# Biased attention: projections of a slot grouped, VectorE's and GpSimd's softmax steps reordered

## Time and profile before

| | |
|---|---|
| time, median of 3 runs | 1973.82 us (1971.61 to 1975.83) |
| profiled execution | 1984.4 us, span 1982.6 us |
| TensorE matmul (PE) busy | 1848.7 us, 93% |
| weight load (PEld) busy | 1353.0 us, 68% |
| VectorE (DVE) busy | 1248.0 us, 63% |
| ScalarE (ACT) busy | 885.0 us, 45% |
| GpSimd (POOL) busy | 660.9 us, 33% |
| granted TensorE clock, mean | 0.981 of full speed |

### The profile page before, as it was taken

The page is one execution under the profiler, slowest core; times in us unless marked ns, Lnnn a source line. Parts: engine busy times, 40 slices in busy tenths (PEclk is TensorE's granted clock), DMA queues, the critical chain, the costliest instruction groups (busy, mean ns, idle before and its releaser), DMA issues. The chain is left out here.

```text
span 1982.6 us, 49580 instructions
## 1 busy us (share of the span) xinstructions
PE 1848.7 (93%) x20002; PEld 1353.0 (68%) x20002; DVE 1248.0 (63%) x2875; ACT 885.0 (45%) x1690; POOL 660.9 (33%) x763
## 2 busy tenths in 40 slices
PE   5899999989999999999999999868898999999987
PEld 2566666668888888888566677546666777777742
DVE  5667767637666666665452222246777777777767
ACT  1433444445555555555422223245563444444434
POOL 1111111113333333332315400266513444444536
PEclk8999999999999999999999999889999999999989
DMA  8000000000000000000100112111100000000001
GB/s 297 1 2 0 0 0 0 1 1 1 1 0 0 0 0 0 0 0 1 75 13 23 33 59 88 55 50 32 22 8 3 2 3 2 2 3 2 3 12 32
DMA packets 31366, 40.94 MB, mean 21 GB/s; under 512 B 5225, under 2 KB 25501, under 8 KB 30708
## 3 DMA queue, kind: packets, MB, share of 16 engines
q1 hardware_dynamic: 27124, 31.98, 4.9%
q0 software_dynamic: 4096, 6.83, 1.5%
HBM read 28.31 MB, written 12.06 MB: 20 GB/s over the span
## 5 line engine op out<-in xcount | busy, mean ns | idle before, releaser
L154 POOL TENSOR_TENSOR rstd<-var_eps,minus_half 128x2 f32<-128x2 f32 (+1 forms) x116 | 92.6, 798 | 373.0 <-DVE var_eps L148 370.8
L1049 POOL TENSOR_TENSOR xa_probs<-xa_probs,xa_total 128x512 f32<-128x512 f32 x128 | 133.0, 1039 | 196.4 <-DVE xa_total L1090 191.7
L1095 DVE TENSOR_REDUCE xa_top<-ps 128x4 f32<-128x512 f32 x128 | 88.1, 688 | 129.5 <-PE ps L914 128.3
L1010 ACT ACTIVATE xa_probs<-xa_probs 128x512 f32<-128x512 f32 x128 | 80.8, 631 | 157.2 <-DVE xa_probs L1098 157.2
L903 PEld LDWEIGHTS ps<-xa_kvT,pack_latent 128*128 128x128 f32 x512 | 97.6, 192 | 66.2 <-issue 43.8
L374 PE MATMUL ps<-la_h2T,pack_moe 128*128 128x512 f32 x256 | 130.0, 616 | 6.0 <-ACT la_hid L573 6.0
L914 PE MATMUL ps<-xa_kvT,xa_qT 128*128 128x128 f32 x1024 | 135.2, 275 | 0.0
L930 PE MATMUL ps<-xa_probsT,xa_kv 128*128 128x512 f32 x256 | 133.2, 602 | 1.9 <-ACT xa_attnT L1019 1.8
L2382 PE MATMUL ps<-ba_inT,pack_latent 128*64 128x128 f32 x1920 | 130.6, 279 | 3.9 <-DVEq L1763 1.2
L903 PE MATMUL ps<-xa_kvT,pack_latent 128*128 128x256 f32 x512 | 132.1, 383 | 1.4 <-PEq L343 1.4
L387 PEld LDWEIGHTS ps<-pack_moe,la_hid 128*128 128x128 f32 x1024 | 120.2, 192 | 14.6 <-issue 12.5
(11 more groups left out here) (344 smaller groups left out, 4108.3 us busy)
## 6 DMA issues: line engine op xcount, KB each, us to landing
expert_weights<-experts_dram SPq DMA_DIRECT2D x8, 768.0 KB, 4.5
slot_rows<-zeros SPq DMA_DIRECT2D x1, 2560.0 KB
expert_rows<-slot_rows SPq DMA_DIRECT2D x8, 320.0 KB, 3.0
result_rows<-ex_result SPq DMA_DIRECT2D x8, 320.0 KB, 2.6
pack_moe<-moe_dram SPq DMA_DIRECT2D x1, 2312.0 KB
pack_latent<-latent_dram SPq DMA_DIRECT2D x1, 2050.0 KB, 13.9
pack_latent<-biased_dram SPq DMA_DIRECT2D x1, 2048.0 KB, 7.5
out_dram<-X SPq DMA_DIRECT2D x8, 256.0 KB, 2.3
```

The costliest lines, as they stand in the source:

```text
L154: pool.tensor_tensor(m.rstd[:, 0:tiles], m.var_eps[:, 0:tiles], m.minus_half[:, 0:tiles], ALU.pow).then_inc(sem.rstd, 1)
L1049: pool.tensor_tensor(probs[:, u % 4], probs[:, u % 4], over(total[:, u % 4], 2, KEYS), ALU.mult).then_inc(probs_ready, 1)
L1095: dve.tensor_reduce(top[:, s % 4], scores, AX.X, ALU.max).then_inc(top_ready, 1)
```

```diff
@@ -2352,6 +2352,10 @@
 
             return probs[:, u % 4].rearrange("p h b k -> p (h b) k")
 
+        def softmax_late(step, ahead, s):
+
+            return not (s == 0 and is_first(step)) and (ahead >= 1 or ahead == 0 and s == 0)
+
         with nc.Block() as block:
 
             @block.tensor
@@ -2457,7 +2461,8 @@
                     top = later(step, -LAG)
                     for s in range(UNITS):
                         if ahead >= 1:
-                            projection(later(step, 1), PER_SLOT * s)
+                            for n in range(PER_SLOT):
+                                projection(later(step, 1), PER_SLOT * s + n)
                         if s == 0 and ahead == 0:
 
                             copied(pe, step, PROJ - 2)
@@ -2465,7 +2470,7 @@
                         if ahead == 0:
                             reach(pe, masked, count(step, UNITS, s))
                             score(k, s)
-                        if s == 2 and exists(top):
+                        if s == 3 and exists(top):
                             turn_top(top)
                         if before and s % 2:
                             if s == 3 and exists(top):
@@ -2475,18 +2480,13 @@
                             top_logits(top)
                         if here and s >= 2 or before and s < 2:
                             turn(step, s - 2)
+                        if s == UNITS - 1 and ahead >= 2:
+                            turn_inputs(later(step, 2))
                         if ahead >= 1:
                             reach(pe, masked, count(step, UNITS, s))
-                            projection(later(step, 1), PER_SLOT * s + 1)
                             score(k, s)
-                        attends = here and s >= 3 or before and s < 3
-                        if attends:
+                        if here and s >= 3 or before and s < 3:
                             attendable(step, s - 3)
-                        if ahead >= 1:
-                            projection(later(step, 1), PER_SLOT * s + 2)
-                        if s == UNITS - 1 and ahead >= 2:
-                            turn_inputs(later(step, 2))
-                        if attends:
                             attend(k if s >= 3 else 1 - k, s - 3)
 
                 for n in range(STEPS + 1):
@@ -2505,6 +2505,10 @@
                         act.wait_ge(proj_done, count(step, PROJ, n + 1))
                         act.activation(projected(k, n), proj_bank(n), ACT.Copy).then_inc(proj_even, 1)
 
+                def exp(step, u):
+                    act.wait_ge(less_top, count(step, UNITS, u + 1))
+                    act.activation(probs[:, u % 4], probs[:, u % 4], ACT.Exp).then_inc(exp_ready, 1)
+
                 def top_rows(top):
                     act.wait_ge(top_turned, count(top, 1, 1))
                     reach(act, topT_kept, count(top, 1, 0))
@@ -2515,18 +2519,18 @@
                     top = later(step, -LAG)
                     for s in range(UNITS):
                         if ahead >= 1:
-                            copy(later(step, 1), 1 - k, PER_SLOT * s)
-                        if s == 2 and exists(top):
+                            for n in range(PER_SLOT):
+                                copy(later(step, 1), 1 - k, PER_SLOT * s + n)
+                        if s == 3 and exists(top):
                             top_rows(top)
+                        if softmax_late(step, ahead, s):
+                            exp(step, s - 1)
                         if here and s >= 2 or before and s < 2:
                             u = s - 2
                             act.wait_ge(probs_turned, count(step, UNITS, u + 1))
                             reach(act, attn_done, count(step, UNITS, u - 1))
                             act.activation(probsT[:, u % 2].rearrange("p a n -> p (a n)"), bank(TURN_BANK), ACT.Copy)\
                                 .then_inc(probsT_ready, 1)
-                        if ahead >= 1:
-                            copy(later(step, 1), 1 - k, PER_SLOT * s + 1)
-                            copy(later(step, 1), 1 - k, PER_SLOT * s + 2)
                         if s == UNITS - 1 and ahead >= 2:
                             inputs(later(step, 2))
                         if here and s >= 3 or before and s < 3:
@@ -2538,9 +2542,8 @@
                             act.activation(attnT[:, t, UH * half:UH * half + UH, :].rearrange("p h (b q) -> p b h q", q=SEQ),
                                            m.ps[:, ATTN_BANK:ATTN_BANK + 2, 0:UH * SEQ].rearrange("p b (h q) -> p b h q", q=SEQ),
                                            ACT.Copy).then_inc(attn_ready, 1)
-                        if here:
-                            act.wait_ge(less_top, count(step, UNITS, s + 1))
-                            act.activation(probs[:, s % 4], probs[:, s % 4], ACT.Exp).then_inc(exp_ready, 1)
+                        if ahead == 0:
+                            exp(step, s)
 
                 run_steps(act, STEPS, body, lead=LEAD)
                 top_rows(step_of(0, STEPS - 1))
@@ -2549,8 +2552,7 @@
             def _(pool):
                 pool.wait_ge(m.loaded_ctx, 16)
 
-                def inputs(step):
-                    norm_root(pool, m, step, ln, 1, 0, NORMS)
+                def input_rows(step):
                     reach(pool, in_turned, count(step, 1, 0))
                     pool.tensor_copy(rows[:], m.C[:, bass.ds(count(step, 2, 0), 2), :]).then_inc(rows_ready, 1)
 
@@ -2571,19 +2573,22 @@
                     for s in range(UNITS if ahead >= 0 else 1):
                         if s == 0 and ahead >= 0 and exists(later(step, -LAG - 1)):
                             keep_top(later(step, -LAG - 1))
-                        if ahead == 0:
+                        first = ahead == 0 or s % 2 == 0
+                        if s == 1 and ahead >= 1 or s == 0 and ahead < 0:
+                            norm_root(pool, m, later(step, 2), ln, 1, 0, NORMS)
+                        if ahead >= 0 and first:
                             add_bias(step, s)
                         if s >= 1 or not is_first(step):
                             u = s - 1
                             pool.wait_ge(inverse_ready, count(step, UNITS, u + 1))
                             pool.tensor_tensor(by_head(u), by_head(u), over(total[:, u % 4], 2, SEQ), ALU.mult)\
                                 .then_inc(probs_ready, 1)
-                        if ahead >= 1:
+                        if ahead >= 0 and not first:
                             add_bias(step, s)
-                        if ahead >= 2 and s == 0:
-                            inputs(later(step, 2))
-                        elif s == 0:
+                        if s == 1 and ahead == 0:
                             norm_root(pool, m, later(step, 2), ln, 1, 0, NORMS)
+                        if s == 1 and ahead >= 2:
+                            input_rows(later(step, 2))
 
                 pool.wait_ge(bias_ready, 1)
                 run_steps(pool, STEPS, body, lead=LEAD)
@@ -2642,36 +2647,55 @@
                         dve.wait_ge(proj_done, count(step, PROJ, n + 1))
                         dve.tensor_copy(projected(k, n), proj_bank(n)).then_inc(proj_odd, 1)
 
+                def summed(step, u):
+                    dve.wait_ge(exp_ready, count(step, UNITS, u + 1))
+                    dve.tensor_reduce(total[:, u % 4], by_head(u), AX.X, ALU.add).then_inc(sum_ready, 1)
+                    dve.wait_ge(sum_ready, count(step, UNITS, u + 1))
+                    dve.reciprocal(total[:, u % 4], total[:, u % 4]).then_inc(inverse_ready, 1)
+
+                def less(step, u):
+                    dve.wait_ge(biased, count(step, UNITS, u + 1))
+                    dve.tensor_reduce(top[:, u % 4], by_head(u), AX.X, ALU.max).then_inc(top_ready, 1)
+                    dve.wait_ge(top_ready, count(step, UNITS, u + 1))
+                    dve.tensor_tensor(by_head(u), by_head(u), over(top[:, u % 4], 2, SEQ), ALU.subtract).then_inc(less_top, 1)
+
                 def body(step, k, ahead):
                     here, before = ahead >= 0, not is_first(step)
                     for s in range(UNITS):
+                        if s == 2 and ahead >= 0:
+                            normed(later(step, 2), (2, 3))
                         if ahead >= 1:
                             copy(later(step, 1), 1 - k, PER_SLOT * s)
+                        if s == 3 and ahead >= 1:
+                            summed(step, 1)
+                            copy(later(step, 1), 1 - k, PER_SLOT * s + 1)
+                        if s == 2 and ahead >= 1:
+                            copy(later(step, 1), 1 - k, PER_SLOT * s + 1)
+                        if softmax_late(step, ahead, s):
+                            less(step, s - 1)
+                        if s < 2 and ahead >= 1:
+                            copy(later(step, 1), 1 - k, PER_SLOT * s + 1)
+                        if ahead >= 1:
```

(43 more changed lines are left out.)

## The result

| | before | after |
|---|---|---|
| time, median of 20 runs each | 1975.84 us (1971.61 to 1979.89) | 1971.59 us (1966.84 to 1975.71) |
| ratio | | 0.9979, 95% interval 0.9973 to 0.9986 |
| profiled execution | 1984.4 us, span 1982.6 us | 1972.83 us, span 1971.0 us |
| PE, PEld, DVE, ACT, POOL busy | 1848.7, 1353.0, 1248.0, 885.0, 660.9 us | 1828.9, 1352.4, 1257.5, 886.8, 657.2 us |

The kernel is 4.25 us faster by the medians. The two spans differ by 11.6 us, but that overstates the change: the profiled execution of before was longer than any of its 20 runs, and the stage that changes began at 1505.1 us in it and at 1499.6 us in the one of after, 5.5 us apart before any changed line ran. So the stage is compared by itself.

What follows compares the result with a forecast made beforehand. The prediction held the stage bound by TensorE's own order, with gaps in its busy time. Per step 1.6 - 0.6 - 0.4 = 0.6 us stays, times 15 about 9 us, giving 1965 us, range 1949 to 1982.

Steps and rivals of the forecast that it cites:

- 15 steps times 0.6 us: In steps that make projections: 1.6 us of gaps saved less 0.6 and 0.4 us of waits, about 9 us in all.
- the gaps: TensorE's idle time at switches of matmul shape: grouping three projections saves 0.41 us a slot, 1.6 us a step.
- two waits: TensorE's new waits in a step: 0.6 us for the first projection's copy, 0.4 us for VectorE's normalisation of the next inputs.
- the third projection's wait: In each slot the third projection waits for the copy of the first: about 0.15 us a slot, 0.6 us a step.
- the inputs' normalisation: In slot 3 the transposes of the next inputs wait for VectorE's normalisation behind other operations: 0.4 us a step.

## Why the prediction was wrong

**The main cause of the measured outcome.** The change made the 15 steps with projections 11.1 us shorter (360.5 to 349.4 us) and the end of the stage 6.0 us longer (34.7 to 40.7 us); the kernel kept about 4 us, 1975.84 to 1971.59 us. The new order of the end took back about half of what the grouping won in the steps. The end is the last step, which has no projections to group, and the slots that close the stage. With the old order put back in the end alone the kernel took 1966.97 us, a ratio of 0.9948 to the kernel before, against 0.9979 with the change as it is. With the new order in the end alone, and nothing else of the change, the kernel was slower than before by a ratio of 1.0017. Both ratios are from a second series of runs, in which the changed kernel itself was not timed; a variant of it that moved one GpSimd instruction and left the times of steps and end as they were had 0.9963 there, 3.0 us more than with the old order.

**The step that failed: 15 steps times 0.6 us, and nothing for the end.** The prediction took a gain for each step with projections and let everything else stand. But the change also moves, in the last step, VectorE's statistics and normalisation by a slot and the transposes for the last stage from slot 2 to slot 3. There the copy of the turned rows came to stand on ScalarE behind an exponential that waits 2.41 us for VectorE, and the output projection's weight loads waited 2.5 us for the copy (its matmuls 2.1). In a step with projections the exponential of that unit runs a slot later, so the copy has nothing of the kind ahead of it. This is the longest new wait of the end and not the only one. Over the whole end the matmuls waited 2.7 us for that copy where they had not before, 1.2 us for a product of GpSimd, and 3.0 us for VectorE's masked scores where it had been 1.4; for the normalised rows they waited 4.1 us instead of 5.9. In sum TensorE was not busy for 13.1 us of the end instead of 10.3. With the new order in the end alone it was 15.0 us.

**The clock's part.** The other 3.1 of the 6.0 us are busy time: the same 458 matmuls took 27.57 us instead of 24.45, at a mean granted clock of 0.76 instead of 0.84. With the two levels counted as 1.0 and 0.5, a mean of 0.76 over 40.7 us is 2 x 0.24 x 40.7 = 19.5 us at 1.2 GHz, and 0.84 over 34.7 us is 11.1 us; the output projection of 16 matmuls takes 3.79 us at that level and 2.05 us at 2.4 GHz. In the first 17.4 us of the end TensorE was busy for 13.91 us before the change and for 11.13 us after it, at nearly the same clock; in what followed the clock was 0.72 after the change. The kernel before:

```profile
1865.60:1883.00 17.40, 13.91 (x277) 12.57 (x278) 15.66 (x36) 6.26 (x12) 11.03 (x13) 0.80 0.02 4
```

The changed kernel:

```profile
1849.00:1866.40 17.40, 11.13 (x263) 9.52 (x264) 14.47 (x35) 6.18 (x12) 11.80 (x13) 0.81 0.01 3
1866.40:1889.70 23.30, 16.44 (x197) 14.30 (x196) 7.46 (x32) 5.26 (x10) 5.05 (x10) 0.72 0.01 1
```

Why the clock then stayed low for so long is not settled. The kernel before with the new end alone waited even longer (2.77 us) and kept a mean clock of 0.93 there. With the one copy moved ahead of the exponential the end took 36.6 us instead of 40.7 at a mean clock of 0.91, and all of the 4.1 us was busy time (27.57 to 23.49 us). But that execution had the higher clock before the copy's turn came: the same 32 matmuls of scores, 11.6 us into the end, took 0.69 us there and 1.13 us with the change as it is. So it is not shown that the wait for the copy holds the clock down, nor how much of the 3.1 us every execution pays.

**What was right: the gaps.** The prediction held that TensorE loses 0.17 us where the shape of the matmuls changes, and that grouping saves 1.6 us of gaps a step, of which two waits give back 1.0. The idle time of the weight loads ahead of the scores and of the product with v, 1600 to 1840 us (about ten steps; busy us, mean ns, idle before), before:

```profile
L2400 PEld LDWEIGHTS ps<-ba_kT_even,ba_qT_even 64*64 64x64 f32 x640 | 11.1, 134 | 6.4 <-issue 6.4
L2420 PEld LDWEIGHTS ps<-ba_probsT,ba_v_even 64*64 64x64 f32 x640 | 11.1, 134 | 6.3 <-issue 6.3
L2400 PEld LDWEIGHTS ps<-ba_kT_odd,ba_qT_odd 64*64 64x64 f32 x640 | 11.1, 134 | 6.4 <-issue 6.4
L2420 PEld LDWEIGHTS ps<-ba_probsT,ba_v_odd 64*64 64x64 f32 x608 | 10.6, 134 | 6.2 <-issue 6.2
```

After:

```profile
L2439 PEld LDWEIGHTS ps<-pack_latent,ba_attnT 128*128 128x128 f32 x320 | 37.2, 191 | 9.1 <-ACT ba_topT L2515 7.4 <-issue 1.7
...
L2390 PEld LDWEIGHTS ps<-pack_latent,ba_inT 128*128 128x128 f32 x82 | 13.0, 188 | 14.9 <-issue 4.8 <-DVE ba_v_even L2648 3.8 <-DVE ba_v_odd L2648 3.8
L2404 PEld LDWEIGHTS ps<-ba_kT_even,ba_qT_even 64*64 64x64 f32 x688 | 12.0, 134 | 3.7 <-issue 3.7
L2424 PEld LDWEIGHTS ps<-ba_probsT,ba_v_odd 64*64 64x64 f32 x672 | 11.8, 135 | 0.0
L2424 PEld LDWEIGHTS ps<-ba_probsT,ba_v_even 64*64 64x64 f32 x640 | 11.3, 135 | 0.0
L2404 PEld LDWEIGHTS ps<-ba_kT_odd,ba_qT_odd 64*64 64x64 f32 x640 | 11.2, 134 | 3.4 <-issue 3.4
```

These gaps fell from 25.3 to 7.1 us; they vanish where one block follows another of the same shape (L2424 behind L2404, both 64x64). The Trainium skill, "TensorEngine Tiling (Array Packing)", section "Key Properties", says that changing the tiling mode drains TensorE; the trace agrees, with 0.17 us at such a change and none between blocks of one shape. Not all of this idle time was lost, though. Twice a step before, the gap was 0.76 us, behind a projection of v, whose two matmuls were still running:

```profile
1711.44 0.30 PEld L2386 LDWEIGHTS ps<-pack_latent,ba_inT 128*128 128x128 f32 x2
1711.46 1.11 PE L2386 MATMUL ps<-pack_latent,ba_inT 128*128 128x512 f32 x2
...
1712.49 0.56 PEld L2420 LDWEIGHTS ps<-ba_probsT,ba_v_odd 64*64 64x64 f32 x32 [0.76 <-issue]
```

What was won shows in the starts of the matmuls: counted from the start of each block to the start of the next, the projections, the scores and the products with v took 17.28 us a step before and 15.84 us after in these ten steps. That is 1.4 us won, where the forecast was 1.0: 1.6 less 0.6 for the third projection's wait.

**What was given back in the steps, and the luck in it.** The prediction took 0.6 us a step for the third projection's wait on the first one's copy and 0.4 us for the inputs' normalisation. Neither cost that. The weight loads do wait for copies (0.20 us ahead of the third q or k projection, 7.6 us in ten steps ahead of the v projections on VectorE alone), but the matmuls of the projections before were still running: three q or k projections take 3.02 us without a gap. No wait for the normalisation shows in the ten steps. All that the matmuls waited for in these 240 us, by the view of waits, is the copy of the turned rows in slot 3 (us in total, times, longest):

```profile
PE ps L2439 <- ACT ba_topT L2515: 5.0, 10, 0.6
```

The prediction had no term for it. From the transposes of these rows to the next block passed 0.89 us where it had been 0.28, 0.6 us a step, and 0.1 us more went at the second output projection. So 1.4 won less 0.7 given back makes the 0.73 us by which a step in the middle of the stage became shorter (24.25 to 23.52 us). The forecast of 0.6 came near it by luck, as one cost that it had not seen stood in for two that did not come. With the first steps the gain was 11.1 us over 15 steps: the part of the sum on the steps held in its amount, the sum without the end did not.

**The rival.** The strongest rival to this account was that the longer end was an accident of the clock in one execution and that the steps gain only about 4 us. Its second half falls: the four executions with grouped projections have steps of 349.4, 350.9, 350.9 and 349.4 us, the two without 360.5 us each. Its first half falls for the waits, since the end's order moves the timed runs by itself in both directions (0.9948 with the old order put back, 1.0017 with the new order alone), and the new order alone made the end longer at a higher clock. For the slower matmuls, 3.1 of the 6.0 us, it stays open: only two executions kept the whole new end together with grouped projections, and in both the clock fell at the same place, 11 us into the end.

## What to carry to other kernels

Count a pipeline's last step and its drain as a term of their own: where the loop's body is shared by steps with and without work ahead, an order that suits the loop can put a ready instruction behind a late one in the last step; here the end gave back 6.0 of the 11.1 us won, 2.9 of them in waits. In an in-order list, look at what each moved instruction now stands behind in every variant of the body, and keep the old order where the filler work is missing. Blocks of matmuls of one shape belong together: here that won 1.4 us of a 24 us step. Idle time of the weight loads is not yet a loss: look whether the matmuls ahead are still running.

## What the runs showed of the hardware

VectorE's subtraction with both inputs in SBUF took 692 ns on average before and 813 ns after, up to 1086 ns, for the same 128x512 shape. It was slow where it met GpSimd at work; the changed kernel's timeline:

```profile
1702.60 1.04 POOL L2584 TENSOR_TENSOR ba_probs<-ba_probs,ba_total 128x512 f32<-128x512 f32 x1 [1.05 <-DVE ba_total L2654]
...
1703.10 1.08 DVE L2660 TENSOR_TENSOR ba_probs<-ba_probs,ba_top 128x512 f32<-128x512 f32 x1
```

It began 0.54 us before GpSimd's product ended and took 0.39 us more than its 0.69. The trace bears this out over 1600 to 1840 us: the 21 subtractions that met no product of GpSimd took 0.69 us, ten that met its last 0.25 us took 0.79 to 0.80, and ten that met its last 0.54 us took 1.08 to 1.09. In the kernel before, ten of them ran beside a 128x4 instruction of GpSimd and the start of a copy, and took 0.69 us all the same. The masking, which reads its scores from PSUM, stayed at 0.69 us. The Trainium skill, "GPSIMD Engine Reference", section "1. Specifications", says that GpSimd's SBUF interfaces are shared with VectorE and that VectorE instructions with two SBUF inputs contend for them; the trace agrees. So the reordering made VectorE's work itself longer by moving the subtraction beside GpSimd's products: over the whole program its same 2875 instructions took 1257.5 us instead of 1248.0, the longer normalisation (591 to 681 ns), whose cause no run shows, among them. What that cost in time was not measured by itself.
